# Attention over the batches: q·k products on VectorE, projections copied by ScalarE with their bias from TensorE, first routing placed earlier

## What was changed

The products of a chunk become one VectorE instruction over 4 x 4 x 128 elements, and GpSimd forms none. Of the projections, VectorE reads only those of chunk 0; for chunks 1 to 3 TensorE first multiplies the identity by the bias row into the same PSUM region, and ScalarE copies the sum. The subtraction of the maximum, the division and the weighted values become one instruction each (the values one for each query batch), GpSimd takes query batches 2 and 3 in chunks 0 to 2 and none in the last chunk, and TensorE takes up the last chunk one query batch at a time. Gain and shift of the two normalisations are folded into two fused instructions a tile instead of one plus passes over all tiles; for the second one the shift is added to the residual beforehand. The router of batch 0 moves ahead of the output projection of batch 3 on TensorE and ahead of the last two normalisations on VectorE, and the routing weights are turned after the first hidden product instead of before it. GpSimd's addition of the output bias to the residual copy moves to the start of the layer, and the load of the last layer's weights waits for the new counts.

```diff
--- before.py
+++ after.py
@@ -29,7 +29,7 @@
 EPS = 1e-5
 ATT_SCALE = float(np.float32(1.0) / np.sqrt(np.float32(DK)))
 BIG = 1e30
-POOL_FROM = 3
+POOL_FROM = 2
 WINDOW, DEV_POW, MASKED = 16.0, 128.0, 1e9
 
 
@@ -418,7 +418,6 @@
         s_ls = sem("local_scores_ready")
         s_lx = sem("local_exps_ready")
         s_lp = sem("local_probs_ready")
-        s_p5 = sem("qk_products_ready")
         s_s5 = sem("mha_shifted_ready")
         s_e5 = sem("mha_exps_ready")
         s_pr5 = sem("mha_probs_ready")
@@ -426,7 +425,6 @@
         s_c5 = sem("mha_values_ready")
         s_av5 = sem("mha_values_summed")
         s_h5 = sem("h_ready")
-        s_pin = sem("qkv_ready")
         s_dve = [sem(f"dve_chain{i}") for i in range(NL + 1)]
         s_pv = sem("values_summed")
         s_yglu = sem("glu_summed")
@@ -749,6 +747,8 @@
 
                 hidden(0)
 
+                if b == 0:
+                    turn_combine(L, 0)
                 have(("CT", L, b))
                 k = start(("B2", L, b), ACC)
                 for i in range(TPB):
@@ -1081,14 +1081,19 @@
                 for i in range(TPB):
                     for b in range(NB):
                         k = start(("QKV", b, i), SMALL)
+                        if i:
+                            pe.matmul(PS[:, k, 0:3 * P], ident, row("in_b"), start=True, stop=False)
                         finish(("QKV", b, i), pe.matmul(PS[:, k, 0:3 * P], XT[:, b, 128 * i:128 * i + 128],
-                                                        win5[:, 0:3 * P], start=True, stop=True))
+                                                        win5[:, 0:3 * P], start=(i == 0), stop=True))
 
                 ks = [start(("AT", c), WIDE) for c in range(2)]
                 for j in range(TPB):
-                    pe.wait_ge(s_c5, j + 1)
-                    pe.wait_ge(s_pv5, j + 1)
+                    if j < TPB - 1:
+                        pe.wait_ge(s_c5, j + 1)
+                        pe.wait_ge(s_pv5, j + 1)
                     for t in range(NB):
+                        if j == TPB - 1:
+                            pe.wait_ge(s_c5, TPB + t)
                         for s in range(NB):
                             mm = pe.matmul(PS[:, ks[t // 2] + t % 2, 128 * j:128 * j + 128], PV5[j % 2][:, t, s, :], ident,
                                            start=(s == 0), stop=(s == NB - 1))
@@ -1106,8 +1111,7 @@
                     finish(("AO", b), mm)
                     if b == NB - 2:
                         mha_front(L, 0)
-                route(L, 0)
-                turn_combine(L, 0)
+                        route(L, 0)
 
             def mha_front(L, b):
                 turn(("T2", L, b), H5[:, TPB * b:TPB * b + TPB, :], s_h5, b + 1)
@@ -1226,6 +1230,18 @@
                 else:
                     link(ins)
 
+            def norm_scaled(which, L, b, src, mid, gain, added, dst):
+
+                n = norms.index((which, L, b))
+                dve.wait_ge(s_stat, n + 1)
+                dve.wait_ge(s_rstd, n + 1)
+                for i in range(TPB):
+                    ins = dve.scalar_tensor_tensor(mid[:, i, :], src[:, i, :], mv[:, n % 2, i, 0:1], gain, ALU.subtract, ALU.mult)
+                link(ins)
+                for i in range(TPB):
+                    ins = dve.scalar_tensor_tensor(dst[:, i, :], mid[:, i, :], rstd[:, n % 2, i:i + 1], added(i), ALU.mult, ALU.add)
+                return ins
+
             def tiles(t, b):
                 return t[:, TPB * b:TPB * b + TPB, :]
 
@@ -1452,13 +1468,10 @@
                 settled(last)
                 if L == 5:
 
-                    y = tiles(XN, b)
+                    x = tiles(X, b)
                     norm_stats("ln2", L, b, d)
-                    norm_apply("ln2", L, b, d, y)
-                    g, s = over(row("ln2_g"), TPB), over(row("ln2_b"), TPB)
-                    link(dve.tensor_tensor(y, y, g, ALU.mult))
-                    link(dve.tensor_tensor(y, y, s, ALU.add))
-                    link(dve.tensor_tensor(tiles(X, b), tiles(X, b), y, ALU.add))
+                    link(dve.tensor_tensor(x, x, over(row("ln2_b"), TPB), ALU.add))
+                    link(norm_scaled("ln2", L, b, d, tiles(XN, b), row("ln2_g"), lambda i: X[:, TPB * b + i, :], x))
 
             def small(t, a, n):
 
@@ -1844,14 +1857,9 @@
 
 
             def mha_layer(L):
-                def project(i):
-
-                    for b in range(NB):
-                        k = made(("QKV", b, i))
-                        read(("QKV", b, i), dve.tensor_tensor(QKV[:, b, i, :], PS[:, k, 0:3 * P], row("in_b"), ALU.add))
-                    settled(("QKV", NB - 2, i))
-                    settled(("QKV", NB - 1, i))
-                    dve.engine_nop().then_inc(s_pin, 1)
+                for b in range(NB):
+                    k = made(("QKV", b, 0))
+                    read(("QKV", b, 0), dve.tensor_tensor(QKV[:, b, 0, :], PS[:, k, 0:3 * P], row("in_b"), ALU.add))
 
                 def parts(j):
                     sc4 = m5[:, j % 2, 0, :].rearrange("p (t s h) -> p t s h", t=NB, s=NB)
@@ -1859,44 +1867,50 @@
                                   for x in range(3))
                     return sc4, mx, sm, rs
 
+                def products(j):
+
+                    settled(("QKV", NB - 2, j))
+                    settled(("QKV", NB - 1, j))
+                    shape = [P, NB, NB, P]
+                    link(dve.tensor_tensor(PROD[j % 2].rearrange("p (t s c) -> p t s c", t=NB, s=NB),
+                                           QKV[:, :, j, 0:P].unsqueeze(2).to_broadcast(shape),
+                                           QKV[:, :, j, P:2 * P].unsqueeze(1).to_broadcast(shape), ALU.mult))
+
                 def scores(j):
 
                     sc4, mx, _, _ = parts(j)
-                    dve.wait_ge(s_p5, j + 1)
+                    if j >= 2:
+                        dve.wait_ge(s_pv5, j - 1)
                     link(dve.tensor_reduce(m5[:, j % 2, 0, :], PROD[j % 2].rearrange("p (x d) -> p x d", d=DK), AX.X, ALU.add))
                     link(dve.tensor_reduce(mx, sc4.rearrange("p t s h -> p t h s"), AX.X, ALU.max))
-                    for t in range(NB):
-                        ins = dve.tensor_tensor(sc4[:, t, :, :], sc4[:, t, :, :], over(mx[:, t, :], NB), ALU.subtract)
-                    ins.then_inc(s_s5, 1)
+                    dve.tensor_tensor(sc4, sc4, mx.unsqueeze(2).to_broadcast([P, NB, NB, NH]), ALU.subtract).then_inc(s_s5, 1)
 
                 def probs(j):
                     sc4, _, sm, rs = parts(j)
                     dve.wait_ge(s_e5, j + 1)
                     link(dve.tensor_reduce(sm, sc4.rearrange("p t s h -> p t h s"), AX.X, ALU.add))
                     link(dve.reciprocal(rs, sm))
-                    for t in range(NB):
-                        ins = dve.tensor_tensor(sc4[:, t, :, :], sc4[:, t, :, :], over(rs[:, t, :], NB), ALU.mult)
-                    ins.then_inc(s_pr5, 1)
+                    dve.tensor_tensor(sc4, sc4, rs.unsqueeze(2).to_broadcast([P, NB, NB, NH]), ALU.mult).then_inc(s_pr5, 1)
                     dve.wait_ge(s_pr5, j + 1)
 
                 def weighted_values(j):
                     sc4, _, _, _ = parts(j)
                     pv = PV5[j % 2]
+                    last = j == TPB - 1
                     if j >= 2:
                         dve.wait_ge(s_av5, j - 1)
-                    for t in range(POOL_FROM):
-                        for s in range(NB):
-                            ins = dve.tensor_tensor(pv[:, t, s, :].rearrange("p (h d) -> p h d", h=NH),
-                                                    spread(sc4[:, t, s, :], DK),
-                                                    QKV[:, s, j, 2 * P:3 * P].rearrange("p (h d) -> p h d", h=NH), ALU.mult)
-                    ins.then_inc(s_c5, 1)
-
-                project(0)
-                project(1)
+                    for t in range(NB if last else POOL_FROM):
+                        ins = dve.tensor_tensor(pv[:, t, :, :].rearrange("p s (h d) -> p s h d", h=NH),
+                                                sc4[:, t, :, :].unsqueeze(3).to_broadcast([P, NB, NH, DK]),
+                                                QKV[:, :, j, 2 * P:3 * P].rearrange("p s (h d) -> p s h d", h=NH), ALU.mult)
+                        if last or t == POOL_FROM - 1:
+                            ins.then_inc(s_c5, 1)
+
+                products(0)
                 scores(0)
-                project(2)
-                project(3)
                 for j in range(TPB):
+                    if j + 1 < TPB:
+                        products(j + 1)
                     probs(j)
                     if j + 1 < TPB:
                         scores(j + 1)
@@ -1904,9 +1918,7 @@
 
                 def finish_h(b):
                     h = tiles(H5, b)
-                    norm_apply("ln1", L, b, h, h)
-                    link(dve.tensor_tensor(h, h, over(row("ln1_g"), TPB), ALU.mult))
```

(52 more changed lines are left out.)

## What the kernel has to compute

```python
# x: (512, 4, 128); T = 512 positions, B = 4 batches, H = 16 heads, D = 8
qkv = x @ in_proj_w.T + in_proj_b                      # 128 -> 384
q, k, v = split(qkv)                                   # (T, B, H, D) each
scores = einsum('tbhd,sbhd->bhts', q, k) * scale       # t and s run over the 4 batches
attn = softmax(scores, axis=-1)
ctx = einsum('bhts,sbhd->tbhd', attn, v)
h = layernorm(x + ctx @ out_w.T + out_b) * ln1_g + ln1_b
logits = h @ router_w.T + router_b
assign = max over the two best experts' indices        # one expert for each row
moe = (gelu(h @ w1[e].T + b1[e]) @ w2[e].T + b2[e]) for e == assign
out = layernorm(h + moe) * ln2_g + ln2_b               # added to the residual
```

## Where the time went without the edit

| | |
|---|---|
| median of 3 runs | 1013.5 us (1010.6 to 1014.9) |
| the profiled execution's own time | 1012.2 us |
| its span in the trace | 1010.2 us |
| mean granted TensorE clock | 0.843 of full speed |
| TensorE matmuls busy | 727.9 us (72%) |
| VectorE busy | 635.3 us (63%) |
| ScalarE busy | 338.7 us (34%) |
| GpSimd busy | 277.9 us (28%) |
| chain that ended last | TensorE 47%, VectorE 28%, GpSimd 8%, issue 7%, ScalarE 5%, DMA 4% |

### Its profile

One profiled execution on the slowest core, in us unless ns is written; L12 is line 12 of the kernel. 1 busy time (PEld: TensorE's weight loads), 2 busy tenths in 40 slices (PEclk: granted clock), 3 DMA queues, 4 the chain that ended last, 5 costly groups with the idle time before them and its releaser, 6 DMA issues.

```text
span 1010.2 us, 13412 instructions
## 1 busy us (share of the span) xinstructions
PE 727.9 (72%) x3916; PEld 451.4 (45%) x3916; DVE 635.3 (63%) x2049; ACT 338.7 (34%) x572; POOL 277.9 (28%) x331
## 2 busy tenths in 40 slices
PE   2577764889965857758674544657868688689998
PEld 1123332889961322227464423645645233245555
DVE  7656867554545666653344568788777577486764
ACT  2446421646542623322121200122323465423231
POOL 4140277530656371030513255220110100000000
PEclk9579975999995877678787585979998899689999
DMA  6127022455742220611301000103011120000000
GB/s 164 47 70 258 11 81 86 147 155 138 200 131 71 54 73 31 220 42 30 110 11 50 1 1 0 70 2 76 1 47 48 37 57 1 1 1 11 11 11 11
DMA packets 70784, 64.87 MB, mean 64 GB/s; under 512 B 9076, under 2 KB 62637, under 8 KB 70202
## 3 DMA queue, kind: packets, MB, share of 16 engines
q1 hardware_dynamic: 53178, 47.36, 16.1%
q0 software_dynamic: 5120, 10.50, 3.6%
q10 hardware_dynamic: 12416, 6.16, 2.1%
HBM read 34.94 MB, written 22.54 MB: 57 GB/s over the span
## 4 chain that ended last, share of the span: by engine, by line
PE 47%; DVE 28%; POOL 8%; issue 7%; ACT 5%; DMA 4%; SPq 1%; DVEq 0%; ACTq 0%; POOLq 0%
PE psum_all L693 4%; PE psum_all L796 4%; PE psum_all L671 4%; DVE s_nmx L1309 4%; PE psum_all L673 3%; PE psum_all L778 3%; PE psum_all L780 3%; PE psum_all L652 3%; PE psum_all L884 3%; DVE s_x_normed L1222 2%; PE psum_all L766 2%; PE psum_all L900 2%; PE psum_all L746 2%; POOL routed_x L2384 2%; POOL s_w L2398 2%
## 5 line engine op out<-in xcount | busy, mean ns | idle before, releaser
L2492 POOL TENSOR_SCALAR s_vare<-s_mv 128x4 f32<-128x4 f32 x40 | 9.6, 240 | 422.0 <-DVE s_mv L1214 421.9
L1309 DVE TENSOR_REDUCE s_nmx<-psum_all 128x4 f32<-128x308 f32 x192 | 83.2, 473 | 49.1 <-PE psum_all L652 43.0
L2065 ACT ACTIVATE s_hT<-psum_all 77x1024 f32<-77x1024 f32 x96 | 95.7, 1017 | 53.6 <-PE psum_all L673 53.5
L652 PE MATMUL psum_all<-s_ks,s_t 128*128 128x308 bf16 x192 | 60.2, 362 | 52.8 <-DVE s_nmx L1309 34.9
L671 PE MATMUL psum_all<-s_t,s_ks 128*77 128x512 bf16 x192 | 85.2, 444 | 10.7 <-ACT s_hT L2065 7.7
L673 PE MATMUL psum_all<-s_t,s_ks 128*77 128x512 bf16 x192 | 84.4, 440 | 0.0
L693 PE MATMUL psum_all<-s_hT,s_v 77*32 77x512 f32 x384 | 61.7, 719 | 22.2 <-ACT s_hT L2065 22.2
L2398 POOL DMA_INDIRECT s_w<-routed_y,s_cT x64 | 62.2, 972 | 55.7 <-issue 55.0
L2384 POOL DMA_INDIRECT routed_x<-s_x_normed,s_cT x64 | 63.2, 987 | 41.2 <-DVE s_cT L1509 22.9
L652 PEld LDWEIGHTS psum_all<-s_ks,s_t 128*128 128x128 bf16 x192 | 18.3, 102 | 110.1 <-DVE s_nmx L1309 69.6
L608 PE MATMUL psum_all<-s_consts,s_x_normed 128*128 128x128 f32 x128 | 24.8, 327 | 56.8 <-DVE s_x_normed L1222 54.2
(11 more groups left out here) (315 smaller groups left out, 1588.8 us busy)
## 6 DMA issues: line engine op xcount, KB each, us to landing
s_t<-q_parts SPq DMA_DIRECT2D x60, 128.0 KB, 2.9
routed_y<-s_hT ACTq DMA_DIRECT2D x22, 256.0 KB, 2.9
s_ks<-s_att SPq DMA_DIRECT2D x72, 77.0 KB, 2.1
s_arena<-in_w SPq DMA_DIRECT2D x2, 2048.0 KB, 12.1
q_parts<-s_qparts SPq DMA_DIRECT2D x10, 384.0 KB, 2.3
s_h<-routed_x SPq DMA_DIRECT2D x48, 64.0 KB
s_x_normed<-routed_x SPq DMA_DIRECT2D x46, 64.0 KB
routed_x<-s_w SPq DMA_DIRECT2D x34, 64.0 KB, 1.5
```

What stands on the lines that cost most here:

```text
L652: pe.matmul(o, T1[:, u % QS, g, 128 * i:128 * i + 128], KS1[:, HPG * g:HPG * g + HPG, SK * b:SK * b + SK], start=True, stop=True))
L1309: read(job, dve.tensor_reduce(nmx[:, u % 2, i, HPG * g:HPG * g + HPG], PS[:, k, 0:HPG * SK].rearrange("p (h s) -> p h s", h=HPG), AX.X, AL ...
L2065: read(("S", L, b, p), nc.scalar.activation(Eexp[:, (PAIRS * u + p) % ES, :, :], PS[0:SK, k:k + 2, :], ACT.Exp))
```

## Forecast, written ahead of the run

The prediction took the attention stage's chain as mostly VectorE, after GpSimd's first products. Its terms there gave -18.5, taken as -16 after TensorE's 3 us back; with -4 and -3 the sum was -23: 990 us, range 979 to 1001.

## On the chip

Run time went down by 3.1%.

The changed kernel takes 979.9 us (median of 10 runs, 975.6 to 989.0) against 1011.9 us for the kernel before (10 runs, 1007.1 to 1016.7): a ratio of 0.969, 95% interval 0.966 to 0.972. The profiled execution took 981.3 us, its span is 979.5 us.

A forecast was written before the change was run, and what follows sets the result against it.

The forecast's parts named there:

- VectorE no longer standing behind the later projections: Attention stage: VectorE leaves the 7.14 us stretch of later projections, -7 us.
- TensorE's doubled work: Attention stage, three chunks: with the bias a chunk takes TensorE 9.8 us against VectorE's about 9, giving back some 3 us.
- The trade between GpSimd and VectorE: Attention stage: products move to VectorE and subtractions stop waiting for GpSimd; terms -2.2, -11 and +8.1 us.
- -11 us for the subtractions: Attention stage: subtractions of the maximum, taken as waiting for GpSimd, fall from 12.5 to about 1.5 us.
- +8.1 for three products: Attention stage: three more products on VectorE add 3 x 2.7 us.
- -2.2 for the first products: Attention stage: GpSimd's first 4.95 us become one VectorE instruction of at most 2.7 us.
- The last overlap: End of the attention stage: the last 3.84 us of TensorE are mostly overlapped, -2.9 us.
- The weighted values: Attention stage: fewer, larger weighted values give about -3.5 us.
- the router and the first normalisation: After attention: batch 0's expert sums stop waiting for routing, fused normalisation saves about 0.3 us four times; -4 us.
- the second normalisation: Second normalisation: half of VectorE's 1.54 us wait for GpSimd is filled and a pass falls away, -3 us.
- The slow case of the prediction: Attention stage: GpSimd holds large VectorE products to three times 2.7 us, TensorE stays slower; about 1019 us, slower 0.03.

## Review

### Why the prediction was right, and where its sizes were not

The direction and the time were right: 990 us with a range of 979 to 1001 was forecast, 979.9 us was measured, at the very edge. The gain is 32 us where 22 were forecast (from the 1011.9 us of the kernel before, timed again).

**The main cause is the projections: their later reads left VectorE's path.** The prediction gave 7 us for VectorE no longer standing behind the later projections, and took 3 back for TensorE's doubled work: 4 in all. The first figure was close and the second was wrong. VectorE's timeline before:

```profile
594.81 1.23 DVE L1851 TENSOR_TENSOR s_arena<-psum_all,s_rows 128x384 f32<-128x384 f32 x2 [0.33 <-PE psum_all L1084]
596.38 1.23 DVE L1851 TENSOR_TENSOR s_arena<-psum_all,s_rows 128x384 f32<-128x384 f32 x2 [0.33 <-PE psum_all L1084]
599.66 2.29 DVE L1866 TENSOR_REDUCE s_att<-s_arena 128x256 f32<-128x2048 f32 x1 [2.05 <-POOL s_arena L2478]
...
606.96 1.01 DVE L1851 TENSOR_TENSOR s_arena<-psum_all,s_rows 128x384 f32<-128x384 f32 x2
...
614.08 1.20 DVE L1851 TENSOR_TENSOR s_arena<-psum_all,s_rows 128x384 f32<-128x384 f32 x2 [0.44 <-PE psum_all L1084]
615.42 0.58 DVE L1875 TENSOR_REDUCE s_att<-s_att 128x64 f32<-128x256 f32 x1
```

The reads of chunk 1 (to 597.6 us) cost nothing, since VectorE then waits for GpSimd's first products anyway. Those of chunks 2 and 3 hold it from 607.0 to 615.4 us, 8.4 us, of which the eight reads themselves are 4.5. After the change none of this is on VectorE's path: 8.4 of the 20.6 us that the stretch from the first projection to the first output projection read has lost, the largest single piece once the products that VectorE took over are set against the subtractions.

An experiment shows the mechanism. With the reading of the projections (and the bias) put back on VectorE alone, one chunk in each turn of its loop, the stretch grew by 12.8 us. A read takes 0.56 us, so four of them a chunk were worth 2.2 us by themselves; a chunk cost 4.2 us. The projections rotate through two PSUM slots, and with VectorE as the only reader TensorE stopped for 8.2 us until VectorE came by, then made the other two batches at 1.28 us each, with VectorE waiting 1.27 and 0.72 us. The 12.8 us are three such chunks and the 8.4 us before the change were two, so the 12.8 are not a share of the 20.6. Copied by ScalarE, the slots are drained while VectorE works on the chunk before.

**TensorE's doubled work was priced at the wrong clock.** The prediction took 0.61 us an instruction from the first projections and got 9.8 us a chunk. Kept busy, TensorE ran the 16 instructions of a chunk in 5.2 us (after the change, from the first row here to the second, where the next chunk begins), below VectorE's turn of 8.47 us, and the 3 us taken back never came:

```profile
595.42 0.81 PE L1085 MATMUL psum_all<-s_rows,s_consts 128*128 128x384 f32 x2
...
600.58 0.81 PE L1085 MATMUL psum_all<-s_rows,s_consts 128*128 128x384 f32 x2
```

Leaving the bias products out altogether did not make the kernel faster (ratio 0.967 against 0.969). The windows of four kernels (length, busy us of PE, PEld, DVE, ACT and POOL with their counts, granted clock, DMA share, GB/s) show the clock of the stretch; first before:

```profile
587.00:655.00 68.00, 37.64 (x175) 27.60 (x176) 50.20 (x113) 4.25 (x9) 30.74 (x36) 0.75 0.06 19
```

changed:

```profile
588.00:636.00 48.00, 39.64 (x200) 29.74 (x201) 37.17 (x45) 9.83 (x21) 7.64 (x8) 0.89 0.08 26
```

changed, but all projections read by VectorE:

```profile
587.00:646.00 59.00, 36.03 (x175) 26.02 (x176) 43.52 (x55) 3.87 (x9) 7.11 (x7) 0.75 0.07 22
```

changed, but the bias left out:

```profile
589.00:639.00 50.00, 36.25 (x181) 27.16 (x181) 37.45 (x44) 9.72 (x21) 7.58 (x7) 0.81 0.11 36
```

The granted clock is a mean over stretches at 1.2 and at 2.4 GHz: 0.75 in the two kernels in which VectorE reads the projections, 0.89 with the change. The Trainium skill, "TensorE: Matmul & The Clock Gate", section "HAM oscillation — how this bites in real kernels", states that TensorE falls back to its lower clock in a long wait and starts the next piece cold. The trace agrees: after the wait of 8.2 us with the reads back on VectorE, 8 projection instructions took 4.79 us, 0.60 us each, against 0.32 us when TensorE was kept busy.

**The trade between GpSimd and VectorE was right, and a little larger than forecast.** The prediction added -11 us for the subtractions, +8.1 for three products and -2.2 for the first products: -5.1. By the chains of waits of the two traces it was -11.0, +6.8 and -2.7: -6.9. With the products back on GpSimd and the subtraction in four instructions the stretch grew by 5.9 us. The reason given for it, subtractions waiting for GpSimd, holds too. Before the change the four subtractions of a chunk took 4.44, 3.71 and 3.70 us while GpSimd formed products or added the bias, and 0.63 us in the last chunk, with GpSimd idle. With both put back those that met GpSimd's products took 2.46 and 3.96 us, the others 0.63. But the -11 is not a loss that stands by itself. With only the products back the stretch grew by 2.2 us: the subtraction in one instruction took 1.17 us at most, and the waiting moved to the weighted values, two of which took 3.42 us beside GpSimd's products instead of 1.28. With only the subtraction split it grew by 2.5 us, of which 0.8 was VectorE's. With the products gone from GpSimd its weighted values run under VectorE's sums over the products. The Trainium skill, "SBUF — State Buffer", section "Who interferes with whom", states that a VectorE instruction with two SBUF inputs and a GpSimd instruction that reads SBUF exclude each other, and that a reduction never contends. Both agree with the traces: the sums over 2048 elements took 2.29 us with GpSimd's values running beside them, as they did without.

**The last overlap did not come.** The prediction took 2.9 us off because TensorE would turn the last chunk while VectorE still made it. After VectorE's last value (631.5 us) TensorE goes on for 3.4 us, before the change for 3.9. It was 64 products behind: it may take up chunk 2 only at 627.4 us, and needs 7.41 us for both chunks. The weighted values themselves were sized right, 1.2 us instead of 2.4 a chunk.

**A loss was missed.** The addition of the output bias on GpSimd was moved to the start of the layer, where VectorE makes the last input normalisation: that went from 1.1 to 3.9 us, and the first projection came 2.8 us later after the same statistics. That the additions are the cause is read from the two timelines alone; moving them away was not tried.

**What follows the attention was close.** For the router and the first normalisation 4 us were forecast and 4.4 measured. With the router of batch 0 (and the old second normalisation, which acts later) put back, the stretch from the last statistics of the first normalisation to the first ones of the second was 32.9 us, against 26.6 as changed and 32.3 before. For the second normalisation 3 were forecast and 5.1 measured. VectorE's own chain between the statistics and the next batch's first sum became only 0.6 us shorter (6.2 to 5.6 us). The rest came from TensorE, whose wait fell from 2.25 to 1.65 us and which then ran 8 products in 1.16 us instead of 2.07. With the old form put back, the stretch after batch 0 was 14.3 us again, against 12.0 in six profiles with the new one; for the next batch the profiles with the new form swing by 1.7 us and prove nothing.

The remaining 3.6 us of the profiled difference lie in code that the change doesn't touch, and no run here says that it caused them; for the forecast they are luck, and they make up for the 2.8 us that it missed. Of the 20.6 us of the stretch the two chains of waits give 8.4 to the projections, 6.9 to the trade, 3.5 to the larger values of chunks 0 to 2, 0.6 to the divisions and 1.6 to the end behind them, with the first projections 0.3 us longer (each rounded). Values and divisions were not put back by a run of their own, and no run has the projections and the products back together. The slow case of the prediction, 1019 us, is not what its terms give: four products at three times 2.7 us add 21.6 us to 990, which is 1012. It did not come; a product took 2.29 us.

### What to carry to other kernels

A small read from PSUM on the busiest engine can cost more than it takes: here 0.56 us a read became 1.05, because with two slots the producer had to refill them while the reader waited. Count the slots, and give the read to an engine that can drain them early. Price work that is added to an idling engine at the clock that the engine will have when it is kept busy; here the added instructions cost nothing that the time shows. When an engine's small instructions look slow, put back one cause at a time before giving the loss a name: here the wait moved to the next instructions when only one of two edits was undone. And say whether a part was put back in its old place; if not, the run prices it in another kernel.

### What was not expected of the hardware

Less work on TensorE did not make the stretch shorter: without the 24 bias instructions its last 64 products took 9.69 us instead of 7.41, at a granted clock of 0.81 instead of 0.89 over the stretch. What set the clock there stays open, for they took 9.04 us in another trace with the bias in place. And a VectorE instruction with one tensor operand in SBUF and two scalars a partition was held up by GpSimd as much as one with two tensors: the input normalisation's instructions took up to 1.30 us beside GpSimd's additions of 1.26 us, 0.35 us otherwise. The Trainium skill, "SBUF — State Buffer", section "Who interferes with whom", names this form among those that can contend; the trace agrees.
